# Mean chunks ahead of the own rows' chunks in a GNN plus mixture-of-experts kernel

## The diff under test

The GNN product takes the mean's four chunks first and the own rows' four after them. All four message sums of an iteration belong to the next block, and a lead-in step before the first iteration takes one more tile through gather and weights. Each tile's gather, statistics and sum are issued one tile further ahead. The second FFN layer's last chunk goes ahead of the router product, and the transposes of the logits go behind chunk 0 of the next iteration. The lists of the other engines are put in a matching order, and buffers are released by new semaphore counts.

```diff
+SUMMED, WEIGHED, LOADED = 4, 5, 6
...
             def iteration(k, i, q):
                 z, h, x_next = live(q, 0), live(q, -1), live(q, 1)
+                n_x = width(q, 1)
+                if q is not None and q == -1:
+                    edges(k, i, -1, q)
                 edges(k, i, 0, q)
                 if x_next:
-                    own(k, i + 1, 0, 2, width(q, 1))
+                    for c in range(2):
+                        own_scale(k, i + 1, c, n_x)
+                    for c in range(2):
+                        own_lo(k, i + 1, c, n_x)
                 edges(k, i, 1, q)
+                if h:
+                    hidden_lo(k, i - 1, 0, width(q, -1))
                 if x_next:
-                    own(k, i + 1, 2, 4, width(q, 1))
+                    for c in range(2, 4):
+                        own_scale(k, i + 1, c, n_x)
+                if h:
+                    hidden_lo(k, i - 1, 1, width(q, -1))
+                edges(k, i, 2, q)
+                if h:
+                    hidden_lo(k, i - 1, 2, width(q, -1))
+                if x_next:
+                    for c in range(2, 4):
+                        own_lo(k, i + 1, c, n_x)
                 if q is not None and q == -1:
                     weight_lo(2 * KC, 4 * KC)
                 if h:
-                    hidden_lo(k, i - 1, 0, width(q, -1))
-                    hidden_lo(k, i - 1, 1, width(q, -1))
-                edges(k, i, 2, q)
-                if h:
-                    hidden_lo(k, i - 1, 2, width(q, -1))
...
             def own_hi(k, i, c, n):
                 act.wait_ge(s_xs, num(k, i, 4, c + 1))
-                at_least(act, s_zk, num(k, i, 4, c - 3))
+                if c < KC - 1:
+                    at_least(act, s_zk, num(k, i, 3, c - 2))
+                else:
+                    at_least(act, s_zo, num(k, i, 4))
                 act.activation(xs_hi[:, c, 0:n], xst[:, c % 2, 0:n], ACT.Copy).then_inc(s_xshi, 1)
 
...
             def iteration(k, i, q):
                 z, h, x_next = live(q, 0), live(q, -1), live(q, 1)
                 n_h, n_z, n_x = width(q, -1), width(q, 0), width(q, 1)
-                more_of(k, i, 0, q)
-                if h:
+                if q is not None and q == -1:
+                    guess_of(k, i, -1, q)
+                    messages_of(k, i, -1, q)
+                if h:
+                    act.wait_ge(s_r, num(k, i, 1))
+                    at_least(act, s_hlo, num(k, i, 4, -4))
+                    act.activation(lgt[:, 0:n_h], r_ps[0:R_COLS, 0:n_h], ACT.Copy).then_inc(s_lgt, 1)
                     act.wait_ge(s_ch, num(k, i, ROUTE_STEPS, 5 - ROUTE_STEPS))
...
                     hidden_hi(k, i - 1, 3, n_h)
-                if tile_live(q, 2, 3):
-                    mean_hi(k, i, 2)
+                mean_of(k, i, 2, q)
                 if z:
                     for c in range(KC):
                         x1_high(k, i, c, n_z)
+                guess_of(k, i, 2, q)
+                if z:
                     act.wait_ge(s_sqs, num(k, i, 3, 3))
                     at_least(act, s_yk, num(k, i, 3, -2))
                     act.activation(sq_hi[:, 0:n_z], sqs[:, 0:n_z], ACT.Copy).then_inc(s_sqhi, 1)
-                next_tile(k, i, 2, q)
+                messages_of(k, i, 2, q)
                 more_of(k, i, 3, q)
-                next_tile(k, i, 3, q)
-                if z:
-                    act.wait_ge(s_r, num(k, i, 1, 1))
-                    at_least(act, s_hlo, num(k, i, 4))
-                    act.activation(lgt[:, 0:n_z], r_ps[0:R_COLS, 0:n_z], ACT.Copy).then_inc(s_lgt, 1)
-                if tile_live(q, 3, 3):
-                    mean_hi(k, i, 3)
+                guess_of(k, i, 3, q)
+                mean_of(k, i, 3, q)
+                messages_of(k, i, 3, q)
 
...
-            def gnn_chunk(k, i, kc, q):
+            def gnn_chunk(k, i, step, q):
+
                 n = width(q, 0)
-                hi, lo, at = (xs_hi, xs_lo, kc) if kc < KC else (mt_hi, mt_lo, kc - KC)
-                if kc < KC:
-                    if q is not None and q == 0 and kc == 0:
-                        pe.wait_ge(s_wlo, KC)
-                    pe.wait_ge(s_xslo, num(k, i, 4, kc + 1))
-                elif kc == KC:
+                own = step >= KC
+                c = step - KC if own else step
+                hi, lo, kc = (xs_hi, xs_lo, c) if own else (mt_hi, mt_lo, KC + c)
+                if step == 0:
                     if q is not None and q == 0:
                         pe.wait_ge(s_wlo, 2 * KC)
                     pe.wait_ge(s_mtlo, num(k, i, 4, 4))
+                elif own:
+                    pe.wait_ge(s_xslo, num(k, i, 4, c + 1))
                 for oc in range(KC):
-                    if kc == 0:
+                    if step == 0:
                         at_least(pe, s_out, num(k, i, 4, oc - 7))
                     f = slice(oc * P, (oc + 1) * P)
-                    nc.tensor.matmul(yz[oc][:, 0:n], wg_hi[:, kc, f], hi[:, at, 0:n], start=kc == 0, stop=False)
-                    nc.tensor.matmul(yz[oc][:, 0:n], wg_hi[:, kc, f], lo[:, at, 0:n], start=False, stop=False)
-                    last = nc.tensor.matmul(yz[oc][:, 0:n], wg_lo[:, kc, f], hi[:, at, 0:n], start=False,
-                                            stop=kc == 2 * KC - 1)
-                    if kc == 2 * KC - 1:
+                    nc.tensor.matmul(yz[oc][:, 0:n], wg_hi[:, kc, f], hi[:, c, 0:n], start=step == 0, stop=False)
+                    nc.tensor.matmul(yz[oc][:, 0:n], wg_hi[:, kc, f], lo[:, c, 0:n], start=False, stop=False)
+                    last = nc.tensor.matmul(yz[oc][:, 0:n], wg_lo[:, kc, f], hi[:, c, 0:n], start=False,
+                                            stop=step == 2 * KC - 1)
+                    if step == 2 * KC - 1:
                         last.then_inc(s_zo, 1)
-                if kc < KC:
+                if step == KC - 1:
+                    last.then_inc(s_zm, 1)
+                elif own and c < KC - 1:
...
                 gnn(0)
+                if h:
+                    turn_logits(k, i - 1, n_h)
                 gnn(1)
-                sums(0)
                 gnn(2)
                 gnn(3)
+                gnn(4)
                 if h:
                     turn_gates(k, i - 1)
-                gnn(4)
+                sums(0)
+                gnn(5)
                 gated_hidden(0)
-                gnn(5)
+                gnn(6)
                 gated_hidden(1)
                 sums(1)
-                gnn(6)
+                gnn(7)
                 gated_hidden(2)
-                gnn(7)
                 gated_hidden(3)
                 sums(2)
                 if h:
                     for kc in range(KC - 1):
                         ffn_chunk(k, i - 1, kc, n_h, z)
+                sums(3)
+                if h:
+                    ffn_chunk(k, i - 1, KC - 1, n_h, z)
                 if z:
                     if q is not None and q == 0:
                         pe.wait_ge(s_wrc, 6)
                     route(k, i, n_z)
-                sums(3)
-                if h:
-                    ffn_chunk(k, i - 1, KC - 1, n_h, z)
-                if z:
-                    turn_logits(k, i, n_z)
 
             pe.wait_ge(s_pre, 22)
             iterations(pe, iteration)
...
             def iteration(k, i, q):
                 z, h, own = live(q, 0), live(q, -1), live(q, 2)
                 n_z, n_h = width(q, 0), width(q, -1)
-                edges3 = [tile_live(q, j, 3) for j in range(4)]
-                edges4 = [tile_live(q, j, 4) for j in range(4)]
+                summed = [tile_live(q, j, SUMMED) for j in range(4)]
+                weighed = [tile_live(q, j, WEIGHED) for j in range(4)]
                 begins = q is not None and q == -1
 
-
-                if edges3[0]:
+                if begins:
+                    first_stats(k, i, -1)
+                    first_weights(k, i, -1)
+                    first_scale(k, i, -1)
+
+
+                if h:
+                    route_step(k, i - 1, 1, 6)
+                if h:
+                    route_step(k, i - 1, 6, ROUTE_STEPS + 1)
+
+                if summed[0]:
                     further_items(k, i, 0)
-                if h:
-                    route_step(k, i - 1, 1, 6)
-                if edges4[0]:
+                if weighed[0]:
                     first_stats(k, i, 0)
-                if h:
-                    route_step(k, i - 1, 6, 16)
-                if edges4[0]:
                     first_weights(k, i, 0)
-                if h:
-                    route_step(k, i - 1, 16, ROUTE_STEPS + 1)
-                if edges3[0]:
+                if summed[0]:
                     mean_lo(k, i, 0)
-                if edges4[0]:
+                if weighed[0]:
                     first_scale(k, i, 0)
                 if begins:
...
 
 
                 if z:
                     gnn_out(k, i, n_z)
-                if edges3[1]:
-                    mean_lo(k, i, 1)
```

(125 more changed lines are left out.)

124 lines of the change are left out of this document (54 added, 70 removed).

## What the kernel has to compute

```python
def gnn(x, w, src, dst):                      # x is layernorm(x)
    summed = segment_sum(x[src], dst, 10000)
    deg = segment_sum(ones, dst, 10000)
    mean = summed / maximum(deg, 1)[:, None]
    return relu(concat([x, mean], -1) @ w.T)  # w: 512 x 1024
x = x + gnn(layernorm(x), w, src, dst)
h = layernorm(x)
p = softmax(h @ Wr + br)                      # 8 experts, top 2 kept
y = sum(cw[:, e, None] * (relu(h @ W1[e] + b1[e]) @ W2[e] + b2[e]) for e in range(8))
out = x + y
```

## The kernel as it stood

| what | before |
|---|---|
| median of three runs, us | 1448.13 (1444.83 to 1448.33) |
| the profiled execution: its time / span of its trace, us | 1447.6 / 1446.0 |
| PE (TensorE matmul) busy | 1156.1 us, 80% |
| DVE (VectorE) busy | 968.2 us, 67% |
| POOL (GpSimd) busy | 752.6 us, 52% |
| ACT (ScalarE) busy | 528.0 us, 37% |
| mean granted TensorE clock | 0.907 |

### One profiled run, no edit

How to read it: one execution, slowest core, us unless ns; L and a number is a source line. 1 busy time by engine, 2 the same in 40 slices (tenths; PEclk the granted TensorE clock), 3 DMA queues, 4 the chain that set the end, 5 groups by cost and what they waited for, 6 DMA issues and landing times.

```text
span 1446.0 us, 24659 instructions
## 1 busy us (share of the span) xinstructions
PE 1156.1 (80%) x5482; PEld 885.1 (61%) x5483; DVE 968.2 (67%) x2628; ACT 528.0 (37%) x1028; POOL 752.6 (52%) x665
## 2 busy tenths in 40 slices
PE   3324979979899898989989898997989879346898
PEld 2123756757676676766767676675767667234666
DVE  7677767777686768668676785868677676237532
ACT  1134334243343423334343343434435353234321
POOL 4566546456464544546456464645556464555221
PEclk7567989999999999999999999999999989667898
DMA  2535232524424153432524334252433423211200
GB/s 81 157 110 151 82 108 71 168 65 140 129 72 151 56 152 84 132 121 70 167 67 131 124 84 140 59 159 68 130 102 106 133 72 108 61 44 30 74 29 29
DMA packets 101910, 145.42 MB, mean 101 GB/s; under 512 B 34725, under 2 KB 46581, under 8 KB 101680
## 3 DMA queue, kind: packets, MB, share of 16 engines
q1 hardware_dynamic: 86616, 97.12, 23.2%
q0 software_dynamic: 14336, 46.17, 10.0%
q10 hardware_dynamic: 728, 0.08, 0.0%
HBM read 122.75 MB, written 20.64 MB: 99 GB/s over the span
## 4 chain that ended last, share of the span: by engine, by line
DVE 27%; PE 25%; issue 23%; ACT 10%; DVEq 5%; DMA 4%; POOL 3%; ACTq 2%; POOLq 1%; SPq 0%
PE yz_ps L950 6%; PE yz_ps L951 6%; PE yz_ps L952 6%; DVE weighted L1232 3%; DVE stat_e L1220 3%; DVEq L362 2%; ACT halves L723 2%; DVE ring L1399 2%; DVE arena L1405 2%; DVE newton_s L1097 2%; DVE hd_lo L1421 2%; ACT mt_hi L753 1%; ACT xs_hi L772 1%; DVE newton_s L1100 1%; DMA edge_further<-edge_list 1%
## 5 line engine op out<-in xcount | busy, mean ns | idle before, releaser
L538 POOL DMA_INDIRECT arena<-in_x,edge x160 | 165.2, 1032 | 175.9 <-DMA edge<-edge_list 131.4
L565 POOL TENSOR_TENSOR halves<-arena,halves 128x512 f16<-128x512 f32 x117 | 136.4, 1169 | 153.7 <-ACT halves L723 97.7
L915 PE MATMUL m_ps<-onehot,halves 128*128 128x128 f16 x936 | 80.2, 238 | 140.8 <-POOL halves L565 100.5
L610 POOL TENSOR_TENSOR xs_lo<-arena,xs_hi 128x512 fp32r<-128x512 f32 (+1 forms) x80 | 99.5, 1264 | 136.3 <-ACT xs_hi L772 136.3
L718 ACT ACTIVATE arena<-arena,shift,scale 128x512 f32<-128x512 f32 x117 | 95.0, 812 | 201.5 <-DVE shift L1246 201.5
L915 PEld LDWEIGHTS m_ps<-onehot,halves 128*128 128x128 f16 x936 | 60.1, 106 | 175.9 <-POOL halves L565 118.1
L614 POOL TENSOR_TENSOR hd_lo<-arena,hd_hi 128x512 fp32r<-128x512 f32 (+1 forms) x80 | 100.7, 1272 | 112.7 <-ACT hd_hi L777 112.3
L950 PE MATMUL yz_ps<-xs_hi,wg_hi 128*128 128x512 f32 (+1 forms) x320 | 138.7, 433 | 22.3 <-DVE ring L1426 22.3
L951 PE MATMUL yz_ps<-xs_lo,wg_hi 128*128 128x512 f32 (+1 forms) x320 | 134.0, 419 | 0.0
L952 PE MATMUL yz_ps<-xs_hi,wg_lo 128*128 128x512 f32 (+1 forms) x320 | 133.1, 416 | 0.0
L950 PE MATMUL yz_ps<-mt_hi,wg_hi 128*128 128x512 f32 (+1 forms) x320 | 130.0, 406 | 2.8 <-DVE mt_lo L1294 2.8
(11 more groups left out here) (191 smaller groups left out, 2567.7 us busy)
## 6 DMA issues: line engine op xcount, KB each, us to landing
x_in<-in_x SPq DMA_DIRECT2D x76, 256.0 KB
arena<-in_xt SPq DMA_DIRECT2D x76, 256.0 KB
ring<-in_xt SPq DMA_DIRECT2D x19, 1024.0 KB, 8.6
out<-ring SPq DMA_DIRECT2D x76, 256.0 KB, 2.3
rdeg<-deg_rows SPq DMA_DIRECT2D x80, 64.5 KB, 4.1
rstd_b<-rstd_rows SPq DMA_DIRECT2D x20, 256.0 KB, 4.0
arena<-in_x,edge POOLq DMA_INDIRECT x160, 5.0
ring<-in_w_gnn SPq DMA_DIRECT2D x2, 1024.0 KB, 8.6
```

The lines of the kernel that those rows point to most:

```text
L538: pool.indirect_dma_start(out=raw[:, slot, a, :], out_offset=None, in_=x[:, :], in_offset=bass.IndirectOffsetOnAxis(ap=edges[:, a, 0:1], a ...
L565: pool.tensor_tensor(msg_lo[:, a, :], msg[:, a, :], msg_hi[:, a, :], op=ALU.subtract).then_inc(s_mlo, 1)
L915: last = nc.tensor.matmul(m_ps[:, c * P:(c + 1) * P], part[:, a, c * P:(c + 1) * P], onehot[:, place + a, :], start=first and c == 0 and p ...
```

## Measured

The kernel now needs 8.6% more time.

| what | before | after |
|---|---|---|
| median, us | 1448.23 | 1572.28 (1568.47 to 1572.62, 4 runs) |
| ratio, with its 95% interval | 1 | 1.0856 (1.0832 to 1.0879) |
| the profiled execution: time / span of its trace, us | 1447.6 / 1446.0 | 1572.6 / 1571.0 |
| PE busy, us | 1156.1 | 1185.7 |
| mean granted TensorE clock | 0.907 | 0.856 |

The account below looks back on a forecast made before the run. The prediction took TensorE to bound the kernel where the change acts. From 1448 us it took 70 us of waits as gone and gave back 15, about 1393 us, with a range of 1355 to 1435.

Parts of the forecast that it names:

- three waits, 79 us: Once a block on TensorE: router for squares 41.4, first GNN chunk for residual adds 22.3, transposes for ScalarE's copy 15.3 us.
- the squares gain 3 us on the router: FFN chunk 3 and a message sum ahead of the router give the squares 3 us more, against a mean wait of 2.6.
- gave back about 15 us: First block waits for all four sums; fourth sum stands close behind GpSimd's low parts: about 15 us added.
- strongest way to be slower: Fourth sum and mean's last low part late, 4 us in each of 20 blocks: about 1458 us; chance of slower 0.08.
- the message sums' 140 us of waits: Message sums wait 100.5 us for GpSimd, 39.8 for the mean's low part, mostly in the last blocks; that chain stays.

## Looking back

### Why the prediction was wrong

The prediction said 1393 us, faster than 1448; the kernel took 1572 us. The main cause lies at the end of each block. There TensorE waits for the fourth message sum, 8.8 us in the mean of the 12 middle blocks, against 0.7 before. Two parts of the change make this wait, and each alone costs about 72 us:

- TensorE's own order at the block's end. That sum's messages end a chain through VectorE, ScalarE and GpSimd, 16.55 us after the third sum before the change. The router's matmuls and its wait, 5.2 us together, used to lie within that time; now only 10 us of work do. The kernel before with this order alone took 1521.8 us, 72 us more, and the messages came 16.56 us after the third sum.
- The rest of the change, most of it the other engines' lists. The chain now ends 18.4 us after the third sum, and the low part of the squares, which the router needs, comes about 16 us after it instead of 12.75. The changed kernel with TensorE's order put back took 1521.3 us, 73 us more than before, and waited 6 us in each block at the router instead of 2.75.

Together they cost 124 us, less than the sum of the two, since both act at the same place.

Step by step:

- The prediction counted three waits, 79 us, and took 70 us of them as gone. The three waits did go: two left no line and one fell from 15.3 to 0.8 us. The step that failed is the next one, that the time goes with them. A wait is worth its length only if nothing else ends at the same place. Here the fourth sum stood a few us behind the router and had its own time of arrival. With its order alone put into the kernel before, the sum waited 6.6 us.
- It had the squares gain 3 us on the router, and so took their arrival as fixed. The arrival moved 3.2 us later with the rest of the change. The wait has no line after the change because TensorE waits even longer at the fourth sum ahead of the router: the squares come about 16 us after the third sum, and without that wait TensorE would be at the router after about 13 us (an estimate from 10 us of work, the sum and a chunk at full clock).
- It gave back about 15 us for the later first block and for a fourth sum that stands close behind GpSimd's low parts. This is the term that was mis-sized. The start as a whole, with the lead-in step, measured 15.6 us more. The fourth sum's waits alone rose by 98 us in the 12 middle blocks. The timeline before showed it already: the fourth sum 16.55 us after the third, with 1.33 us of wait in front of it although the router's 2.75 us of wait and its ten matmuls had gone by in between. TensorE's work up to a waiting instruction has to be subtracted from the arrival of what it waits for.
- Its strongest way to be slower was 4 us in each of 20 blocks for the fourth sum and the mean's last low part, about 1458 us (without the 15 us given back; with them 1473). The place was right for the fourth sum, and the size was half: 8.4 us in a typical block, and not the wait alone, since after it the next 11 matmuls start 0.43 us apart instead of 0.235, about 2 us more a block. The mean's low part made one wait of 1.7 us.
- It put most of the message sums' 140 us of waits into the last blocks. In the trace before, 58 us of them, with the longest single wait of 22.4 us, lie ahead of the first FFN and 45 us in the last blocks.
- A new wait that the prediction didn't have: the third spread of the gates waits 2.3 us a block for ScalarE. In most middle blocks ScalarE stands behind a VectorE instruction of two elements a partition that lasts about 4.4 us beside GpSimd; in the others another VectorE instruction of the same tile is held there instead. With GpSimd's scaling of two own-row chunks moved behind another low part, that wait went from 46.6 to 6.5 us in all and the kernel took 1545.4 us.
- The loss is not bound to TensorE's new order. With that order kept, and only VectorE's, ScalarE's and GpSimd's lists re-ordered (the fourth gate multiply earlier, the fourth tile's messages ahead of the residual's split, GpSimd's scaling later), the kernel took 1478.4 us and its 12 middle blocks 742.8 us, against 742.5 before the change and 814.1 after it.

A middle block adds up, in the mean of the 12. Before, its waits were 2.9 us (router), 0.7 (fourth sum), 0.7 (other sums), 0.9 (transposes), 1.3 (residual adds) and 0.1 (gate spreads), 6.6 us in all; after, 8.8 (fourth sum) and 2.3 (gate spread), 11.1 in all. That is 4.6 us more. TensorE's busy time rose from 55.3 to 56.7 us, 1.4 us more, with the same matmuls and more of them at half clock. The block went from 61.9 to 67.8 us, 6.0 more; over 12 blocks that is 72 of the 125 us.

What stays open: the four blocks whose tiles have two items cost 37.8 us more after the change, and 19.4 us of it were still there with all the list moves. In the trace the second item of the third tile waits 5 to 6 us there, an extra wait that the one-item blocks don't have; it was not taken away in a run. In three of these blocks and in the one behind them, a VectorE product of the edge weights that takes 0.25 us elsewhere lasts 10.6 us, beside eight GpSimd operations without a pause (at 1158.59 us for one); the squares' low part and the fourth sum's messages stand behind it. Before the change the longest such hold in these blocks was 5.6 us, with all the list moves 5.2 us. How much of the 37.8 us this makes was not tested. The later start was not taken apart either. The lists of the kernel before were not given the same moves, so how much of what they brought is owed to the change is not separated from a gain that the old order could have had too. Which of the list changes brought the squares and the messages later was tested only for the moves named here.

### What to carry to other kernels

Before a wait is counted as won, find when the next instruction's operand arrives, not how long it waited: work taken away from the time before that arrival turns into a wait of the same length. Here 5.2 us of router and wait were taken from in front of the fourth sum, and its wait grew from 1.3 to 6.6 us. When several in-order engines pass a block's tail among them, follow that chain first and move its late links on the engines that carry it; reordering the busiest engine alone moved the wait here and lengthened it. Waiting is to be charged with the lower clock that follows it: here 95 us more of idle time came with 30 us more of busy time for the same matmuls.

### What the runs showed of the hardware

- A VectorE instruction of two elements a partition lasted 4.45 us, from 0.63 us before a run of three GpSimd operations without a pause until they were done, where the same one lasts 0.23 us beside an idle GpSimd (at 747.68 us in the trace before). With two of the three operations moved away it lasted 1.92 us. What held it in the first 0.63 us, while a gather on GpSimd was ending, is not shown. Newton steps with two inputs lasted 1.19 us, not 0.16, beside four GpSimd operations of 1.23 us each, and one of them ended at each change from one operation to the next. The Trainium skill, page "SBUF — State Buffer", section "Who interferes with whom", says that VectorE and GpSimd share a port pair, that a tensor_scalar can take it, and that the loser is blocked for the whole instruction; the trace agrees with the blocking (4.45 us), and shows the first kind held through three instructions in a row. A weight product of 128x128 was held through eight (10.6 us, at 1158.59 us in the trace after).
- After an idle time of 8.4 us TensorE's matmuls started 0.43 us apart for some 5 us, at a granted clock of 0.67 over 9 us, then 0.235 us apart at 1.00. That is the lower of its two levels, 1.2 GHz, and then 2.4.
- Shorter waits were followed by the lower clock too, but not each time. After the gate spread's wait of 2.44 us eight matmuls started about 0.43 us apart, from 1.5 us behind the wait's end. After the router's wait of 2.75 us the matmuls kept 0.235 us in the block shown of before; at 372.49 us in the same trace, after a wait of the same length, the router's groups of four lasted 1.89 and 1.86 us instead of 1.09 and 1.07.
